# Query/key weights and x first, the other weights later; two queues for the first batch's restacking; step orders laid out anew

**Profiler page.** One profiled execution on the slowest core, in us unless ns is written; L12 is line 12 of the kernel. 1 busy time (PEld: TensorE's weight loads), 2 busy tenths in 40 slices (PEclk: granted clock), 3 DMA queues, 4 the chain that ended last, 5 costly groups with the idle time before them and its releaser, 6 DMA issues.

```text
span 2235.5 us, 50276 instructions
## 1 busy us (share of the span) xinstructions
PE 2053.9 (92%) x14454; PEld 1992.1 (89%) x14454; DVE 1581.2 (71%) x4748; ACT 1579.7 (71%) x4959; POOL 456.0 (20%) x715
## 2 busy tenths in 40 slices
PE   5699999999999999999999999999999999999985
PEld 4699999999999999999999999999999999999974
DVE  3667777676777777777777777777677777777663
ACT  3777777677777777777777777777777777777752
POOL 0012222111222112222211222211222221222221
PEclk8899999999999999999999999999999999999997
DMA  4412222222122222222222222222222122222200
GB/s 132 109 48 63 59 57 60 73 59 67 47 64 53 73 64 63 54 66 50 67 73 55 67 52 59 58 73 65 62 50 69 46 71 67 60 55 58 60 6 14
DMA packets 141391, 136.90 MB, mean 61 GB/s; under 512 B 22564, under 2 KB 141352, under 8 KB 141352
## 3 DMA queue, kind: packets, MB, share of 16 engines
q1 hardware_dynamic: 141352, 136.42, 24.5%
HBM read 48.24 MB, written 12.58 MB: 27 GB/s over the span
## 4 chain that ended last, share of the span: by engine, by line
PE 73%; DVE 10%; issue 8%; POOL 3%; ACT 3%; SPq 1%; DMA 1%; DVEq 0%; POOLq 0%; ACTq 0%
PE bank L510 9%; PE bank L515 9%; PE bank L511 9%; PE bank L500 7%; PE bank L502 7%; PE bank L501 7%; PE bank L596 4%; PE bank L612 4%; PE bank L586 3%; PE bank L609 3%; PE bank L663 2%; DVE pt_lo L999 2%; PE bank L519 2%; POOL um L1173 2%; DVE um L1063 2%
## 5 line engine op out<-in xcount | busy, mean ns | idle before, releaser
L784 ACT ACTIVATE prob<-prob,nmax 128x256 f32<-128x256 f32 x768 | 380.8, 499 | 0.0
L779 ACT ACTIVATE junk<-prob 128x256 bf16<-128x256 f32 x768 | 311.1, 410 | 9.6 <-DVE nmax L973 8.8
L999 DVE TENSOR_TENSOR pt_lo<-bank,pt_hi 128x512 fp32r<-128x512 f32 x384 | 259.4, 683 | 67.2 <-ACT pt_hi L793 63.9
L510 PE MATMUL bank<-h_hi,w_hi 128*128 128x256 f32 x1152 | 300.7, 289 | 3.3 <-ACT h_hi L845 1.6
L973 DVE CUSTOM_DVE_ANT_0 prob<-bank,adj_in 128x256 f32<-128x256 f32 x768 | 291.6, 418 | 16.4 <-PE bank L586 12.2
L511 PE MATMUL bank<-h_hi,w_lo 128*128 128x256 f32 x1152 | 294.1, 283 | 0.0
L596 PE MATMUL bank<-ident,prob 128*128 128x128 f32 x1536 | 227.1, 277 | 47.0 <-DVE pt_lo L999 24.1
L1047 DVE TENSOR_TENSOR m_lo<-bank,m_hi 128x512 fp32r<-128x512 f32 x192 | 132.2, 689 | 181.0 <-ACT m_hi L860 181.0
L596 PEld LDWEIGHTS bank<-ident,prob 128*128 128x128 f32 x1536 | 180.1, 142 | 65.5 <-DVE pt_lo L999 26.7
L1156 POOL TENSOR_TENSOR ho_lo<-heads,ho_hi 128x256 fp32r<-128x256 f32 x96 | 71.2, 742 | 787.9 <-ACT ho_hi L813 787.9
L793 ACT ACTIVATE pt_hi<-bank 128x512 fp32r<-128x512 f32 x384 | 223.1, 593 | 6.5 <-PE bank L596 4.4
(11 more groups left out here) (146 smaller groups left out, 5748.1 us busy)
## 6 DMA issues: line engine op xcount, KB each, us to landing
stack<-qk_part SPq DMA_DIRECT2D x1152, 64.0 KB, 2.0
xin<-in_x_dram SPq DMA_DIRECT2D x32, 384.0 KB, 3.4
x<-in_x_dram SPq DMA_DIRECT2D x32, 384.0 KB, 3.3
out_dram<-cz SPq DMA_DIRECT2D x32, 384.0 KB, 3.7
adj_in<-in_adj_dram SPq DMA_DIRECT2D x32, 256.0 KB, 2.7
um<-in_adj_dram SPq DMA_DIRECT2D x32, 256.0 KB, 2.7
prob<-in_L_gnn_Wq_dram SPq DMA_DIRECT2D x3, 192.0 KB, 2.4
prob<-in_L_gnn_Wk_dram SPq DMA_DIRECT2D x3, 192.0 KB, 3.7
```

What stands on the lines that cost most here:

```text
L510: pe.matmul(o, lh, rh, start=k == 0, stop=False)
L779: act.activation(junk[:, n, :], prob[:, h // 2 % 2, h % 2, n, :], ACT.Abs, accum_out=asum[:, h, n:n + 1]).then_inc(s_abs, 1)
L784: act.activation(p, p, ACT.Exp, bias=nmax[:, h, n:n + 1], scale=-1.0, accum_out=esum[:, h, n:n + 1]).then_inc(s_exp, 1)
L999: dve.tensor_tensor(pt_lo[:, ks, :], bank[bank_of(f"P{h}")][:, :].rearrange("p (k n) -> p k n", k=NT), r32(pt_hi[:, ks, :]), ALU.subtract) ...
```

**Old kernel.**

| what | us |
|---|---|
| median of 3 runs | 2240.97 (2226.58 to 2244.54) |
| profiled execution, its time / its span | 2237.21 / 2235.5 |
| TensorE matmul busy | 2053.9 (92%) |
| VectorE busy | 1581.2 (71%) |
| ScalarE busy | 1579.7 (71%) |
| GpSimd busy | 456.0 (20%) |
| chain that ended last | PE 73%, DVE 10%, issue 8%, POOL 3%, ACT 3% |

**Task.**

```python
q, k, v = x @ Wq.T, x @ Wk.T, x @ Wv.T + bv           # x: (32, 256, 384), 12 heads of 32
p = softmax(q @ k.T * 384 ** -0.5 + 2 * adj)          # a row of zero scores gives zeros
x = layernorm(x + (p @ v) @ Wo.T + bo)
h = x
for l in range(2):
    u_left, u_right = (h @ (h @ W[l].T).T / sqrt(384) for W in (W_left, W_right))
    u = where(upper_or_diagonal, u_left * adj, u_right * adj_upper.T)
    e = exp(u) * adj
    ctx = (e / (sum(e) + 1e-10)) @ (h @ W_lin[l].T + b_lin[l])
    h = relu((ctx - mean) / (std + 1e-3) * ln_a[l] + ln_b[l])
out = layernorm(x + h)
```

**Patch.** Ahead of body 0 only the six slices of the query and key weights are turned and split, each in a staging area of its own, and x is asked for between them. The value and output weights join the late slices: two after the first QK step of body 0, four after the third; body 1 keeps its eighteen. The adjacency is asked for after x, the vectors of the layer norm after the first restacking. In body 0 each of the three query/key chunks has a part buffer of its own (`qk_part`, `pt_hi`, `pt_lo`), and half of its restacking transfers are issued by ScalarE, on its own DMA queue, the others by SyncE. All lists of steps are rearranged, and six entries of the table of PSUM banks (`XT0`, `XT1`, `QK2`, `O0`, `R1`, `R2`) change.

```diff
-    EARLY = LEFT(0) * HC
-    NSTAGE = 5
+    EARLY = V_ * HC
+    NSTAGE = 6
...
-        wstage = prob[:, :, :, :, :].rearrange("p a b c d -> p (a b c d)")
+        wstage = [prob[:, :, :, :, :].rearrange("p a b c d -> p (a b c d)")[:, k * H:(k + 1) * H] for k in range(NSTAGE - 1)]
+        wstage.append(x1[:, 0, :])
...
             "sp": [
-                ("AT",), ("QK", 0), ("XT",), ("store",), ("QK", 1), ("adj",), ("V",), ("QK", 2),
+                ("AT",), ("XT",), ("store",), ("QK", 0), ("V",), ("adj",), ("QK", 1), ("QK", 2),
...
             "pe": [
-                ("V",), ("T", 0), ("S", 2), ("T", 1), ("S", 3), ("PV", 0), ("ht", 0), ("S", 4), ("AT",),
-                ("m", 0, 0), ("S", 5), ("m", 0, 1), ("T", 2), ("XT",), ("lin", 0), ("T", 3), ("PV", 1), ("S", 6),
-                ("PV", 2), ("QK", 0), ("m", 0, 2), ("PV", 3), ("R", 0), ("u", 0, 0), ("S", 7), ("T", 4), ("T", 5),
-                ("u", 0, 1), ("S", 8), ("u", 0, 2), ("T", 6), ("PV", 4), ("T", 7), ("PV", 5), ("ctx", 0), ("PV", 6),
-                ("T", 8), ("S", 9), ("PV", 7), ("S", 10), ("ht", 1), ("QK", 1), ("S", 11), ("R", 1), ("m", 1, 0),
-                ("m", 1, 1), ("lin", 1), ("m", 1, 2), ("S", 0), ("u", 1, 0), ("T", 9), ("T", 10), ("PV", 8),
-                ("u", 1, 1), ("u", 1, 2), ("PV", 9), ("PV", 10), ("T", 11), ("S", 1), ("QK", 2), ("PV", 11),
-                ("R", 2), ("ctx", 1), ("O",),
+                ("V",), ("T", 0), ("S", 2), ("T", 1), ("S", 3), ("PV", 0), ("ht", 0), ("AT",), ("S", 4), ("PV", 1),
+                ("m", 0, 0), ("m", 0, 1), ("XT",), ("T", 2), ("lin", 0), ("S", 5), ("T", 3), ("S", 6), ("m", 0, 2),
+                ("PV", 2), ("S", 7), ("u", 0, 0), ("R", 0), ("PV", 3), ("QK", 0), ("u", 0, 1), ("u", 0, 2),
+                ("T", 4), ("T", 5), ("S", 8), ("PV", 4), ("T", 6), ("ctx", 0), ("T", 7), ("PV", 5), ("S", 9),
+                ("T", 8), ("PV", 6), ("PV", 7), ("S", 10), ("ht", 1), ("S", 11), ("QK", 1), ("m", 1, 0),
+                ("m", 1, 1), ("lin", 1), ("R", 1), ("T", 9), ("m", 1, 2), ("u", 1, 0), ("u", 1, 1), ("T", 10),
+                ("S", 0), ("u", 1, 2), ("PV", 8), ("PV", 9), ("T", 11), ("QK", 2), ("R", 2), ("PV", 10), ("PV", 11),
+                ("ctx", 1), ("S", 1), ("O",),
             ],
             "act": [
-                ("V",), ("T", 0), ("zc",), ("T", 1), ("ht", 0), ("AT",), ("S", 2), ("m", 0, 0), ("S", 3), ("XT",),
-                ("S", 4), ("m", 0, 1), ("T", 2), ("S", 5), ("lin", 0), ("T", 3), ("S", 6), ("QK", 0), ("OV", 0),
-                ("m", 0, 2), ("T", 4), ("T", 5), ("S", 7), ("u", 0), ("e", 0), ("T", 6), ("S", 8), ("H", 0),
-                ("T", 7), ("z", 0), ("T", 8), ("ht", 1), ("QK", 1), ("OV", 1), ("S", 9), ("m", 1, 0), ("m", 1, 1),
-                ("S", 10), ("S", 11), ("lin", 1), ("m", 1, 2), ("H", 1), ("T", 9), ("T", 10), ("u", 1), ("T", 11),
-                ("e", 1), ("QK", 2), ("OV", 2), ("H", 2), ("S", 0), ("S", 1),
+                ("V",), ("T", 0), ("zc",), ("T", 1), ("ht", 0), ("AT",), ("S", 2), ("S", 3), ("m", 0, 0), ("XT",),
+                ("m", 0, 1), ("T", 2), ("S", 4), ("lin", 0), ("T", 3), ("S", 5), ("S", 6), ("m", 0, 2), ("OV", 0),
+                ("QK", 0), ("S", 7), ("T", 4), ("u", 0), ("T", 5), ("e", 0), ("T", 6), ("S", 8), ("T", 7), ("z", 0),
+                ("H", 0), ("ht", 1), ("S", 9), ("m", 1, 0), ("m", 1, 1), ("QK", 1), ("T", 8), ("S", 10), ("lin", 1),
+                ("OV", 1), ("T", 9), ("S", 11), ("m", 1, 2), ("T", 10), ("u", 1), ("T", 11), ("H", 1), ("e", 1),
+                ("QK", 2), ("OV", 2), ("H", 2), ("S", 0), ("S", 1),
             ],
             "dve": [
-                ("zc",), ("V",), ("T", 0), ("S", 2), ("ht", 0), ("S", 3), ("T", 1), ("S", 4), ("S", 5), ("m", 0, 0),
-                ("residual",), ("XT",), ("T", 2), ("store",), ("S", 6), ("m", 0, 1), ("lin", 0), ("N", 0), ("T", 3),
-                ("QK", 0), ("OV", 0), ("m", 0, 2), ("S", 7), ("T", 4), ("u", 0), ("T", 5), ("S", 8), ("e", 0),
-                ("N", 1), ("ctx", 0), ("T", 6), ("z", 0), ("T", 7), ("S", 9), ("S", 10), ("T", 8), ("ht", 1),
-                ("QK", 1), ("m", 1, 0), ("m", 1, 1), ("S", 11), ("OV", 1), ("lin", 1), ("m", 1, 2), ("T", 9),
-                ("T", 10), ("u", 1), ("N", 2), ("T", 11), ("S", 0), ("e", 1), ("QK", 2), ("OV", 2), ("S", 1),
-                ("ctx", 1), ("O",), ("LN",),
+                ("zc",), ("V",), ("T", 0), ("S", 2), ("T", 1), ("ht", 0), ("S", 3), ("residual",), ("S", 4),
+                ("m", 0, 0), ("N", 0), ("XT",), ("store",), ("m", 0, 1), ("T", 2), ("S", 5), ("S", 6), ("lin", 0),
+                ("T", 3), ("S", 7), ("m", 0, 2), ("OV", 0), ("QK", 0), ("u", 0), ("T", 4), ("T", 5), ("e", 0),
+                ("S", 8), ("ctx", 0), ("T", 6), ("z", 0), ("T", 7), ("S", 9), ("S", 10), ("S", 11), ("ht", 1),
+                ("N", 1), ("m", 1, 0), ("m", 1, 1), ("QK", 1), ("lin", 1), ("T", 8), ("T", 9), ("OV", 1),
+                ("m", 1, 2), ("N", 2), ("u", 1), ("S", 0), ("T", 10), ("T", 11), ("e", 1), ("QK", 2), ("OV", 2),
+                ("ctx", 1), ("S", 1), ("O",), ("LN",),
             ],
...
-        LATE_AFTER = {"pool": {}, "sp": {"QK": 6}, "pe": {"QK": 6}, "act": {"QK": 6}, "dve": {"QK": 6}}
+        LATE_AFTER = {"sp": ((0, 0, 6), (6, 6, 6)), "pe": ((2, 0, 4), (6, 6, 6)), "act": ((2, 0, 4), (6, 6, 6)),
+                      "dve": ((2, 0, 4), (6, 6, 6))}
...
-            late = EARLY
+            late = EARLY + 6 * (fixed and body == 1)
...
+        def qk_parts(c, first):
+
+            return (qk_part, pt_hi, pt_lo)[c] if first else qk_part
+
+        def restack(eng, parts, c, j, r):
+
+            a, step = ((0, 2), (0, 3), (1, 1))[r]
+            h = PER * c + j
+            return eng.dma_start(r32(stack[HD * r:HD * (r + 1), :, h, :]),
+                                 r32(parts[HD * j:HD * (j + 1), a:a + step + 1:step, :])).then_inc(stacked[h // 2], 16)
...
             for i in range(EARLY):
-                if i >= NSTAGE:
-                    sp.wait_ge(s_wt, i - NSTAGE + 1)
                 load_slice(i)
-                if i == 7:
+                if i == HC - 1:
                     load_x(0)
-                    load_adj(0)
-                if i == NSTAGE - 1:
-                    for n, b in enumerate(BIAS):
...
+            for n, b in enumerate(BIAS):
+                sp.dma_start(bias_raw[n], b.rearrange("(a h) -> a h", a=1)).then_inc(s_bias, 16)
+            load_adj(0)
+            for i in range(EARLY, EARLY + 2):
...
+                            if first and j % 2:
+                                continue
+                            for r in range(3):
+                                restack(sp, qk_parts(c, first), c, j, r)
+                        if first and c == 0:
+                            sp.wait_ge(s_blo, len(BIAS))
+                            for i in range(EARLY + 2, EARLY + LSTAGE):
+                                load_slice(i)
+                        if first and c == 1:
+                            place_biases()
+                        if first and c == HC - 1:
+                            load_columns()
...
+                        if fixed and t == 1 and m == 0:
+                            for g in range(2):
+                                act.wait_ge(stacked[g], 16 * 6)
+                        elif not first:
                             for g in ((2 * m - 2) % PAIRS, (2 * m - 1) % PAIRS):
                                 act.wait_ge(stacked[g], at(t if m > 0 else t - 1, 16 * 6, 16 * 6))
-                        act.activation(qk_part[:, 0:3:2, :],
+                        act.activation(qk_parts(m, first)[:, 0:3:2, :],
                                        bank[bank_of(f"QK{m}")][:, :].rearrange("p (a n) -> p a n", a=2),
                                        ACT.Copy).then_inc(qk_hi, 1)
+                        if first:
+                            act.wait_ge(qk_lo, m + 1)
+                            for j in (1, 3):
+                                for r in range(3):
+                                    restack(act, qk_parts(m, first), m, j, r)
...
```

More of the change, by code:

```diff
@@ L146, in w_slice @@
             if i < EARLY:
-                return wstage[:, i % NSTAGE * H:(i % NSTAGE + 1) * H], s_w[i % NSTAGE], 16 * (i // NSTAGE + 1)
+                return wstage[i], s_w[i], 16
             k, turn = (i - EARLY) % LSTAGE, (i - EARLY) // LSTAGE
@@ L276, in adj_resnorm_kernel @@
             "sp": [
-                ("AT",), ("QK", 0), ("XT",), ("store",), ("QK", 1), ("adj",), ("V",), ("QK", 2),
+                ("AT",), ("XT",), ("store",), ("QK", 0), ("V",), ("adj",), ("QK", 1), ("QK", 2),
             ],
             "pe": [
[8 rows of a table removed]
[8 rows of a table added]
             ],
             "act": [
[6 rows of a table removed]
[6 rows of a table added]
             ],
             "dve": [
[7 rows of a table removed]
[7 rows of a table added]
             ],
             "pool": [
```

(64 more changed lines are left out.)

**After the run.** New time over old: 0.9724, so faster.

The changed kernel takes 2177.93 us (median; 2177.7 to 2178.92) against 2242.76 us for the kernel before in the same rounds; the ratio is 0.9724, 95% interval 0.9683 to 0.9764. So 65 us are gone, 2.8%. The profiled execution of the kernel before, 2237.21 us, was a little shorter than its median.

The account below looks back on a forecast made before the run. The prediction took TensorE to bound the filled bodies, losing time only in short waits, and one batch's chain to set the start; 2241 - 15 (start) - 25 (filled bodies) = 2201 us, range 2165 to 2236 us.

Parts of the forecast that it names:

- the two places: The start, where one batch is alone, and the filled bodies, where TensorE loses time only in short waits.
- the chief mechanism: Filled bodies: T 4, T 5 and S 8 behind the first layer's last u fill the chain, about 1.1 us.
- both terms of the sum: Start and body 1 together about 15 us saved; filled bodies 25 us saved.
- 0.8 us a batch in the filled bodies, 25 us in all: Filled bodies: more independent work in the chain u, e, ctx, z, ht cuts TensorE's pt_lo waits, 2.8 us a batch.
- VectorE's u 0 no longer stands behind a split: First layer, filled bodies: VectorE's u 0 is no longer behind a pt_lo of 0.60 us.
- 15 us from the start: Start and body 1: value weights, restacking issues and adjacency together save about 15 us.
- 4 us for the value weights out of the way: Start: taking the value weights out from ahead of the first queries saves an estimated 4 us.
- half the restacking issues on each queue: Start: halving the 36 restacking issues of about 0.60 us on each queue saves up to 10.8 us.
- 4 us for value weights split later: Start: splitting value weights between the steps gives back perhaps 4 us.
- 4 us for the adjacency: Body 1: SyncE asks for the adjacency before a restacking it stood behind, saving an estimated 4 us.
- 36 issues of 21.6 us: Start: the chain was read as passing 36 restacking issues on one queue, some 21.6 us, before TensorE's first attention stage.
- T 7 and PV 5 behind ctx would leave TensorE idle ahead of it, 2290 us: First layer: strongest opposing case, TensorE short of work before e 0, net 2 us a batch lost, 2290 us.

**Why the prediction was right, and where its sizes were off.**

The prediction was 2201 us (2165 to 2236) with faster by over 1% as the likeliest; 2178 us was measured. The direction, the two places and the chief mechanism held; both terms of the sum were mis-sized, the filled bodies too low and the start too high.

**The main cause of the outcome** is the order of the steps in the first graph layer, from the last u to ht. With this stretch alone put back in TensorE's, ScalarE's and VectorE's lists the kernel takes 2240.9 us instead of 2177.9 us, as long as the kernel before. TensorE waits in that stretch for u, e, ctx and the normalisation, and the stretch takes 9.8 us before and 9.9 us after. The change puts two transposes and a score product into this time, and other products between ctx and the first PV that needs the late split. In one body TensorE's waits in the stretch fell from 2.89 to 1.56 us; in the whole run its waits for the split of the probabilities fell from 90.4 to 48.1 us. That the filling is what shortens the waits is read from these traces; no run changes the filling and nothing else.

**"0.8 us a batch in the filled bodies, 25 us in all."** The term was too small. The prediction took about 1.1 us of work moved into the chain and 0.60 us at u 0, and counted on 0.8 us without saying why not more. The ordinary body fell from 66.0 to 64.85 us, 34.5 us in 30 bodies. The largest of the old waits, 1.57 us right behind ctx, was in the prediction's total of 90.4 us, but the new work that it counted stands ahead of ctx; the new order behind ctx brought this wait to 0.66 us, at the step that now waits there. And the sum had no term for the clock. Before, seven of 30 bodies were 1.3 to 2.8 us longer than the ordinary one, 12.7 us together; after, none. These two make up the 46.7 us that the filled bodies gave, to 0.5 us.

**"VectorE's u 0 no longer stands behind a split."** That was told as a gain beside the filling, but u 0 was not late before: it starts 0.26 us before TensorE goes on from the last u to its next product in the kernel before, and 0.25 us in the changed one. The new place is the condition for the filling. With VectorE's order alone put back the kernel took 2290.1 us, with TensorE's alone 2279.6 us, both slower than the kernel before. In the first case VectorE stood 72 us longer at a split whose transpose TensorE had moved behind u. In the second, part of the loss is a bank that two neighbouring steps then shared, 48.5 us of waiting, so that run gives no clean price.

**"15 us from the start."** The sum took 4 us for the value weights out of the way, up to 10.8 us for half the restacking issues on each queue, less 4 us for value weights split later, and 4 us for the adjacency. The trace shows 9.4 us up to the first batch's values and 0.4 us in body 1; with the old start put back the kernel took 2187.5 us, 9.5 us more.

The first queries were split 24.78 - 17.93 = 6.9 us earlier, where 4 were expected. From there to the first batch's values on VectorE it took 25.3 us before and 22.7 us after, so 2.6 us, where 10.8 less 4 were expected. What failed is the reading of the chain: ahead of the values it passes not through 36 issues of 21.6 us but through 22 of 14.2 us; 12 more stand on it only in body 1. Nor did TensorE's first attention stage begin at 47.6 us: that is the second half of the value product, and the first half began at 36.5 us before and at 36.4 us after. After the change the chain still passes through 18 issues by ScalarE, 12.0 us. Two waits for a restacking to land, 4.1 us on the chain, are gone with the one shared part buffer; the splits of the value weights, for which TensorE stands 8.1 us, have come in. With all transfers on one queue the kernel took 2184.5 us, 6.5 us more, through the bias rows queued behind them.

The 4 us for the adjacency in body 1 did not come, although the chain passed through its transfer. In the whole run before VectorE waited for it once, 1.9 us, and after not at all; TensorE's wait for the weight slice that VectorE split behind it went from 2.7 to 2.0 us, and all TensorE's idle time in body 1 from 17.7 to 16.2 us. A transfer on the chain is worth no more than what the engines stood idle for it. That the sum for the start came within 6 us is in part luck: the queries gave more than counted on, the issues and the adjacency less.

**"T 7 and PV 5 behind ctx would leave TensorE idle ahead of it, 2290 us."** It did not happen: TensorE waits 0.22 us between the last u and ctx, since T 4, T 5, S 8 and T 6 fill that place.

A further 3.1 us came at the end, which was not in the sum. They go with the lists: with the old lists and the new start the end is 2223.7 - 2090.8 = 132.9 us, with the new lists and the old start 2183.1 - 2054.0 = 129.1 us, measured from the last batch's values.

**What to carry to other kernels.**

Where the bound engine waits in the middle of a dependent chain, measure the chain's length and the work inside it: if the length stays, independent work moved into it takes the place of waiting: here about 1 us of work moved in went with 1.15 us gained in each body. Move a step in all the engines' lists that share it, and look at which bank its neighbour writes; a list that fits alone can cost more than the old one. Count what a chain passes through only between the two points in question, and not over the whole window. Look also at what else stands behind a row of transfers on a queue, since that may be what the next stage waits for.

**What the runs showed of the hardware that was not expected.**

Several short waits can be followed by a stretch at a lower clock. In the kernel before, the 10 us of one body with the most waiting, and the 10 us after them, then the same 10 us of the body ahead (columns as in the rows by stretch: stretch, length, busy us and instructions of TensorE's matmuls, its weight loads, VectorE, ScalarE and GpSimd, granted clock, DMA share, GB/s):

```profile
398.00:408.00 10.00, 7.12 (x46) 6.11 (x46) 8.40 (x29) 6.74 (x22) 2.81 (x4) 1.00 0.44 120
408.00:418.00 10.00, 10.00 (x72) 10.00 (x71) 4.03 (x11) 7.56 (x21) 0.00 (x0) 0.83 0.12 26
...
332.00:342.00 10.00, 7.12 (x47) 6.12 (x46) 8.36 (x29) 6.71 (x22) 2.81 (x4) 1.00 0.44 121
```

TensorE was idle for 2.9 of 10 us, no single wait longer than 1.6 us, and then had a mean granted clock of 0.83: part of the time at 1.2 instead of 2.4 GHz, though it was busy all through. The same stretch of the body before (332 to 342 us) had the same idle time and no fall followed. Why some bodies and not others is open. The spread of the times goes with the clock: 2177.7 to 2178.92 us after, 2226.58 to 2246.24 us before, and of 17 executions of the kernel before in one set of runs the fastest, 2226.2 us, had a mean granted clock of 0.983 and the slowest, 2245.66 us, one of 0.973. No run here changed the clock alone.

The Trainium skill's page "TensorE: Matmul & The Clock Gate" (Part 1: The HAM clock gate) says that "the default state is throttled, and activity releases the throttle"; by that rule idle time can take the clock away, and the trace agrees in part: with 63 us of idle time in 30 bodies the mean granted clock was 1.00, with 101 us it was 0.99, but 23 of those 30 bodies kept the full clock.
